# A selective-scan block: end states by transposes on TensorE, the last position's product on VectorE

### Which function is being tuned?

```python
x = x + mamba(layernorm(x))
x = x + int8_matmul(layernorm(x), rhs)

# in mamba, per chunk of 128 positions (D_INNER = 1024, D_STATE = 16)
xi, z = split(x @ in_proj_w.T)
xc = silu(conv1d(xi)); xp = xc @ x_proj_w.T
delta = softplus(xp[..., 0:1] * dt_w + dt_b)
Bp, Cp = xp[..., 1:17], xp[..., 17:]
A_bar = exp(delta[..., None] * A)
A_cum = exp(minimum(cumsum(log(maximum(A_bar, EPS))), LOG_CLAMP))
wcum = cumsum(BX / maximum(A_cum_shifted, EPS))
h_chunk = A_cum * wcum / maximum(A_bar, EPS) + h[:, None] * A_cum
y = einsum('bls,blds->bld', Cp, h_chunk) + D_param * xc
h = h_chunk[:, -1]                      # carried into the next chunk
out = (y * silu(z)) @ out_proj_w.T
```

### What does the change do?

TensorE transposes the 8 blocks of `hend` against a 16x16 identity, in place of multiplying them with the selection. The column for the last position is gone with it, and so are `clast`, its transposition, its half of the copy to `ct`, and `last_marks`. C of the last position now comes from `proj` by a transfer that spreads one row of 16 values over 128 partitions. VectorE multiplies it, less one, with the transposed end states (`fix_parts`, 128 partitions x 8 x 16), adds up over the 16 states (`fix_sum`), and multiplies with the gate as before. The order of the slots is unchanged.

```diff
+            def load_c_end(t):
+                wait(front_act, at(FRONT_ACT, t, "proj"))
+                if t.shift(-2) is not None:
+                    wait(end_dve, at(END_DVE, t.shift(-2), "fix_parts"))
+                sp.dma_start(c_end[t.parity][:, :],
+                             proj[P - 1:P, 1 + NS:NPROJ].unsqueeze(1).to_broadcast([1, P, NS])).then_inc(c_end_loaded, 16)
...
+                    if s == 9 and more:
+                        load_c_end(nxt)
...
             def front_proj(t):
                 if prev is not None:
                     act.wait_ge(front_dve, at(FRONT_DVE, prev, "dt_lin"))
+                    act.wait_ge(c_end_loaded, 16 * t.n)
...
             def front_ct(t):            # TensorE
-                pe.wait_ge(front_dve, at(FRONT_DVE, t, "c_last"))
-                nc.tensor.transpose(fbank[0:NS, 0:P], crow[t.parity][:, :], ident[:, :])
-                nc.tensor.transpose(fbank[0:NS, P:2 * P], clast[:, :], ident[:, :]).then_inc(front_pe, 1)
+                pe.wait_ge(front_dve, at(FRONT_DVE, t, "c_rows"))
+                nc.tensor.transpose(fbank[0:NS, 0:P], crow[t.parity][:, :], ident[:, :]).then_inc(front_pe, 1)
...
             def end_hT(t):
                 for k in range(KI):
-                    last = nc.tensor.matmul(ends[:, k, :], hend[t.parity][:, k * P:(k + 1) * P], ct[t.parity][:, 1, P - NH:],
-                                            start=True, stop=True)
+                    last = nc.tensor.transpose(ends[:, k, :], hend[t.parity][:, k * P:(k + 1) * P], ident[0:NS, 0:NS])
...
             def front_rows(t):          # VectorE
-                nc.vector.scalar_tensor_tensor(out=clast[:, :], in0=c, scalar=last_row, in1=last_marks[:, :],
-                                               op0=ALU.mult, op1=ALU.add).then_inc(front_dve, 1)
...
             def end_h(t):
                 dve.wait_ge(gate_row_loaded, GATE_ROW * (t.n + 1))
+                dve.wait_ge(c_end_loaded, 16 * (t.n + 1))
                 nc.vector.tensor_reduce(hm[:, 0:1], ends[:, :, 1:NS], AX.XY, ALU.max, apply_absolute_value=True).then_inc(end_dve, 1)
-                nc.vector.tensor_tensor(fix_gated[:, :], ends[:, :, NS], gate_last[:, :], ALU.mult).then_inc(end_dve, 1)
+                nc.vector.scalar_tensor_tensor(out=fix_parts[:, :, :],
+                                               in0=c_end[t.parity][:, :].unsqueeze(1).to_broadcast([P, KI, NS]),
+                                               scalar=-1.0, in1=ends, op0=ALU.add, op1=ALU.mult).then_inc(end_dve, 1)
+                dve.wait_ge(end_dve, at(END_DVE, t, "fix_parts"))
+                done(nc.vector.tensor_reduce(fix_sum[:, :], fix_parts[:, :, :], AX.X, ALU.add),
+                     end_dve, at(END_DVE, t, "fix_sum"))
+                nc.vector.tensor_tensor(fix_gated[:, :], fix_sum[:, :], gate_last[:, :], ALU.mult).then_inc(end_dve, 1)
```

More of the change, by code:

```diff
@@ L25 @@
 NPROJ = 2 * NS + 1
-NH = NS + 1
 GATE_ROW = 16 * KI
@@ L50 @@
 NORM_PE = ("xnT",)
-FRONT_DVE = ("halo_in", "tap0a", "tap1a", "tap2a", "tap0b", "tap1b", "tap2b", "halo_out", "b_rows", "c_rows", "c_last", "dt_lin", "under", "poly",
+FRONT_DVE = ("halo_in", "tap0a", "tap1a", "tap2a", "tap0b", "tap1b", "tap2b", "halo_out", "b_rows", "c_rows", "dt_lin", "under", "poly",
              "log1p", "delta", "dx")
@@ L56 @@
 FRONT_POOL = ("skip",)
-END_DVE = ("gate", "habs", "fixg", "flag", "fixed", "x2", "stats", "mean_var", "var_eps", "square", "refine", "rstd",
+END_DVE = ("gate", "habs", "fix_parts", "fix_sum", "fixg", "flag", "fixed", "x2", "stats", "mean_var", "var_eps", "square", "refine", "rstd",
            "xn2", "amax", "scale", "inv", "scaled", "out")
@@ L142, in mamba_block @@
         not_last = sb("not_last", [P, 1])
-        last_marks = sb("last_marks", [P, NS])
         keep = sb("keep", [P, PAIRS])
@@ L164, in mamba_block @@
         proj = sb("proj", [P, NPROJ])
-        clast = sb("clast", [P, NS])
+        c_end = [sb(f"c_end{i}", [P, NS]) for i in range(2)]
         gate = [sb(f"gate{i}", [P, DI]) for i in range(2)]
@@ L168, in mamba_block @@
         brow = [sb(f"brow{i}", [P, NS]) for i in range(2)]
-        ct = [sb(f"ct{i}", [NS, 2, P]) for i in range(2)]
+        ct = [sb(f"ct{i}", [NS, P]) for i in range(2)]
         delta = [sb(f"delta{i}", [P, DI]) for i in range(2)]
@@ L193, in mamba_block @@
         gate_last = sb("gate_last", [P, KI])
+        fix_parts = sb("fix_parts", [P, KI, NS])
+        fix_sum = sb("fix_sum", [P, KI])
         fix_gated = sb("fix_gated", [P, KI])
@@ L225, in mamba_block @@
         eblocks4 = ebank[:, :].rearrange("p (k t) -> p k t", t=P)
-        ends = ebank[:, 0:KI * NH].rearrange("p (k j) -> p k j", j=NH)
+        ends = ebank[:, 0:KI * NS].rearrange("p (k j) -> p k j", j=NS)
         conv_loaded = sem("conv_loaded")
@@ L267, in mamba_block @@
         carry_in = sem("carry_in")
+        c_end_loaded = sem("c_end_loaded")
         state_full = sem("state_full")
@@ L388, in load_gate_row @@
                         .then_inc(gate_row_loaded, 16)
+            def load_c_end(t):
[4 more added lines that the diff above has]
+                             proj[P - 1:P, 1 + NS:NPROJ].unsqueeze(1).to_broadcast([1, P, NS])).then_inc(c_end_loaded, 16)
             def body(t, more, more2):
                 prev, nxt = t.shift(-1), t.shift(1)
+                if prev is None:
+                    load_c_end(t)
                 if prev is not None:
@@ L438, in _ @@
             nc.gpsimd.memset(hfirst[:, :], 0.0)
-            nc.gpsimd.memset(last_marks[:, :], 0.0)
             for column, value in ((square_bias, SQUARE_BIAS), (below, -JOIN), (above, 1.0 + JOIN), (ln_join, 0.0),
@@ L454, in _ @@
             nc.gpsimd.affine_select(out=tri_upto[:, :], in_=ones[:, :], compare_op=ALU.is_ge, fill=0.0, base=0,
-                                    pattern=[[1, P]], channel_multiplier=-1)
-            nc.gpsimd.affine_select(out=last_marks[:, :], in_=last_marks[:, :], compare_op=ALU.not_equal, fill=1.0, base=NH - P,
-                                    pattern=[[-1, NS]], channel_multiplier=1).then_inc(consts_pool, 1)
+                                    pattern=[[1, P]], channel_multiplier=-1).then_inc(consts_pool, 1)
             pool.wait_ge(consts_pool, 2)
-            nc.gpsimd.affine_select(out=last_marks[:, :], in_=last_marks[:, :], compare_op=ALU.not_equal, fill=-1.0, base=1 - P,
-                                    pattern=[[0, NS]], channel_multiplier=1).then_inc(consts_pool, 1)
-            pool.wait_ge(consts_pool, 3)
             def skip(t):
@@ L712, in front_ct @@
                 if earlier is not None:
-                    act.wait_ge(end_pe, at(END_PE, earlier, "hT"))
                     act.wait_ge(carry_logs, carry_at(earlier))
-                evacuate(t, "ct", ct[t.parity][:, :, :], fbank[0:NS, 0:2 * P].rearrange("s (a t) -> s a t", a=2))
+                evacuate(t, "ct", ct[t.parity][:, :], fbank[0:NS, 0:P])
             def front_total(t, h):
@@ L906, in _ @@
         def _(pe):
-            pe.wait_ge(consts_pool, 3)
+            pe.wait_ge(consts_pool, 2)
             def consts_turned():
@@ L992, in front_total @@
                                  start=True, stop=True).then_inc(front_pe, 1)
-            emptied = {"hT": (end_dve, END_DVE, "fixg"), "flag": (end_dve, END_DVE, "flag"), "yT0": (end_act, END_ACT, "yT0"),
+            emptied = {"hT": (end_dve, END_DVE, "fix_parts"), "flag": (end_dve, END_DVE, "flag"), "yT0": (end_act, END_ACT, "yT0"),
                        "yT1": (end_act, END_ACT, "yT1"), "attn": (end_dve, END_DVE, "x2"),
@@ L1198, in done @@
                 dve.wait_ge(s, value)
-            dve.wait_ge(consts_pool, 3)
+            dve.wait_ge(consts_pool, 2)
             nc.vector.tensor_copy(ident_bf[:, :], ident[:, :])
@@ L1434, in finish @@
                         stand(dve)
-                        nc.vector.tensor_scalar(csel[:, :], ct[t.parity][:, 0, :], ident[0:NS, s:s + 1],
+                        nc.vector.tensor_scalar(csel[:, :], ct[t.parity][:, :], ident[0:NS, s:s + 1],
                                                 keep[0:NS, bass.ds(t.p, 1)], ALU.mult, ALU.mult)
```

### What did one profiled run look like?

One profiled execution on the slowest core, in us unless ns is written; L12 is line 12 of the kernel. 1 busy time (PEld: TensorE's weight loads), 2 busy tenths in 40 slices (PEclk: granted clock), 3 DMA queues, 4 the chain that ended last, 5 costly groups with the idle time before them and its releaser, 6 DMA issues. The chain is left out here.

```text
span 5698.1 us, 66627 instructions
## 1 busy us (share of the span) xinstructions
PE 5579.6 (98%) x16152; PEld 2641.1 (46%) x16152; DVE 5337.9 (94%) x7057; ACT 3731.3 (65%) x4615; POOL 2463.4 (43%) x2139
## 2 busy tenths in 40 slices
PE   8999999999999999999999999999999999999998
PEld 3444444444444444444444444444444444444443
DVE  7999999999999999999999999999999999999997
ACT  5666666666666666666666666666666666666664
POOL 3444444444444444444444444444444444444443
PEclk9999999999999999999999999999999999999998
DMA  2212112122121121221211212212112122121120
GB/s 70 19 14 19 18 18 19 17 16 20 15 19 18 15 21 17 16 20 15 19 18 15 20 15 18 20 15 19 17 16 21 15 18 20 15 19 17 16 19 12
DMA packets 158545, 106.68 MB, mean 19 GB/s; under 512 B 121024, under 2 KB 121024, under 8 KB 158016
## 3 DMA queue, kind: packets, MB, share of 16 engines
q1 hardware_dynamic: 158016, 100.71, 19.3%
HBM read 42.63 MB, written 16.78 MB: 10 GB/s over the span
## 5 line engine op out<-in xcount | busy, mean ns | idle before, releaser
L496 POOL TENSOR_SCALAR room<-total,limit 128x1024 f32<-128x1024 f32 x1024 | 1190.5, 1163 | 3140.1 <-DVE conv L1266 498.0
L754 ACT ACTIVATE decay<-cum,neg_a 128x1024 f32<-128x1024 f32 x1024 | 1137.5, 1111 | 1451.5 <-PE cum L1068 1445.4
L1078 PE MATMUL state<-sources,tri_upto 128*128 128x512 f32 x4096 | 1955.0, 600 | 60.6 <-DVE term L1415 60.6
L1068 PE MATMUL cum<-step,tri_before 128*128 128x512 f32 x4096 | 1925.0, 592 | 0.1
L1415 DVE SCALAR_TENSOR_TENSOR term<-state,crow,decay 128x1024 f32<-128x1024 f32 x1024 | 1313.3, 1283 | 220.1 <-PE state L1078 208.8
L1425 DVE TENSOR_TENSOR acc<-acc,term 128x1024 f32<-128x1024 f32 x1024 | 1347.5, 1316 | 0.2
L1402 DVE SCALAR_TENSOR_TENSOR sources<-cum,brow,dx 128x1024 f32<-128x1024 f32 x1024 | 1306.0, 1275 | 7.5 <-ACT cum L770 7.5
L1068 PEld LDWEIGHTS cum<-step,tri_before 128*128 128x128 f32 x4096 | 773.6, 190 | 951.0 <-issue 933.3
L770 ACT ACTIVATE cum<-room,pos_a 128x1024 f32<-128x1024 f32 x1024 | 1143.6, 1117 | 98.3 <-POOL room L496 85.4
L1078 PEld LDWEIGHTS state<-sources,tri_upto 128*128 128x128 f32 x4096 | 747.7, 190 | 910.5 <-issue 847.0
L485 POOL TENSOR_SCALAR step<-delta,limit 128x1024 f32<-128x1024 f32 x1024 | 1144.5, 1118 | 43.3 <-DVE delta L1317 43.3
(11 more groups left out here) (127 smaller groups left out, 3643.1 us busy)
## 6 DMA issues: line engine op xcount, KB each, us to landing
hfirst<-hrows SPq DMA_DIRECT2D x496, 64.0 KB, 3.9
xt<-in_x SPq DMA_DIRECT2D x64, 256.0 KB, 2.8
hrows<-term SPq DMA_DIRECT2D x1024, 4.0 KB, 1.7
xres<-in_x SPq DMA_DIRECT2D x64, 256.0 KB, 2.8
out_x<-xres SPq DMA_DIRECT2D x64, 256.0 KB, 2.2
gate_last<-gate SPq DMA_DIRECT2D x512, 0.5 KB, 2.1
hrows<-hrows SPq DMA_DIRECT2D x64, 64.0 KB, 2.3
win<-in_w_in SPq DMA_DIRECT2D x2, 1024.0 KB, 9.1
```

What stands on the lines that cost most here:

```text
L496: nc.gpsimd.tensor_scalar(room[:, :], total[:, :], limit[:, s:s + 1], 0.0, ALU.min, ALU.max).then_inc(limited, 1)
L754: nc.scalar.activation(decay[s % 4][:, :], cum[s % 2][:, :], ACT.Exp, scale=neg_a[:, s:s + 1]).then_inc(decay_ready, 1)
L1068: last = nc.tensor.matmul(cum[s % 2][:, cols], tri_before[:, :], step[s % 2][:, cols], start=True, stop=True)
L1078: last = nc.tensor.matmul(state[:, cols], tri_upto[:, :], source[s % 2][:, cols], start=True, stop=True)
```

### How long did it take before?

| what | value |
|---|---|
| median of three runs | 5702.53 us |
| profiled execution, its own time | 5699.83 us |
| its span | 5698.1 us |
| TensorE (PE) busy | 5579.6 us, 98% |
| VectorE (DVE) busy | 5337.9 us, 94% |
| ScalarE (ACT) busy | 3731.3 us, 65% |
| GpSimd (POOL) busy | 2463.4 us, 43% |
| VectorE idle before the term (L1415) until the state matmul (L1078) | 208.8 us in 381 waits |
| TensorE idle before the state matmul (L1078) until the term (L1415) | 60.6 us in 134 waits |
| mean granted TensorE clock | 0.995 |

### What happened to the run time?

The kernel needs nearly the same time, 0.3% less.

The kernel took 5687.58 us after the change (median of six runs, 5681.92 to 5690.53) against 5702.89 us before in the same session (5701.85 to 5705.2). The ratio is 0.997, with a 95% interval from 0.996 to 0.998: 15.3 us faster, or 0.27%. The forecast was 5697 us, in a range of 5680 to 5710 us.

A forecast was written before the change was run, and what follows sets the result against it. Neither engine alone was taken to set the pace; TensorE and VectorE hand over one state bank. VectorE's 0.80 us idle in slot 3, less about 0.70 us new work, left 0.1 us, 6 us over 64 tiles: 5697 us, range 5680 to 5710.

The forecast's parts named there:

- The size of the whole: Whole kernel: 0.1 us per tile over 64 tiles makes 6 us, giving 5697 us; within 0.2% had chance 0.60.
- a case that had been given 0.27: Whole kernel: the outcome of being faster by over 0.2%, chance 0.27.
- the new steps would fill the idle time: Slot 3, VectorE: about 0.70 us of new work fills nearly all of the 0.80 us idle before the next term.
- The size per tile: Slot 3: its term starts about 0.1 us earlier in each tile.
- the price of the two steps: Slot 3, VectorE: product 345 ns, sum 277 ns, some 40 ns for each of two waits; about 0.70 us together.
- TensorE's saving: Slot 3: eight transposes take about 1.0 us against 1.95 us for sixteen matmul passes; states come roughly 0.95 us earlier.
- TensorE's lead would turn into waiting: Slot 7: TensorE's remaining lead of some 0.85 us becomes more waiting for its term, on top of 0.28 us.
- The dropped clast work: Slot 9: the VectorE step (223 ns) counts nothing, as VectorE soon waits again; the dropped transpose saves TensorE about 0.1 us.
- The small extra transfer stays hidden: Transfer of the C row: has several slots of time and should cost nothing.

### Why was the prediction right, and where it was short?

**The main cause.** In slot 3 TensorE's state matmul and VectorE's own work run side by side, and the later one sets the next term. The transposes took TensorE's part from 1.89 to 0.59 us, and the two new VectorE steps (the product with the C row and its sum over the states) filled nearly all of the room that this opened. From the term of slot 2 to the term of slot 3 it took 5.95 us before and 5.81 us after. With the two steps left out it took 5.07 us and the kernel 5637.97 us, 59.8 us less than the kernel before of the same session. So the transposes opened 0.88 us per tile, the new steps took 0.74 us of it back, and 0.14 us was left. That is 8.7 us in 62 tiles, the largest part of the 15.3 us that the kernel gained.

**The size of the whole: short.** The forecast had a gain of 6 us and gave 0.60 to a change within 0.2%. The kernel gained 15.3 us, 0.27%, a case that had been given 0.27. The time still lies in the range of 5680 to 5710 us, but 6 to 7 us of the gain come from outside slot 3, for which the forecast had no term; that the range took them in is owed to its width.

**That the new steps would fill the idle time: right.** The forecast read the 0.80 us of idle time ahead of the term of slot 3 as the limit on what a faster TensorE could bring, and put the new VectorE work into it. Adding that work alone to the kernel before left the time where it was (ratio 1.0003, 0.9993 to 1.0012), with the idle time down from 0.80 to 0.16 us. Doing it twice in the kernel after made the median tile 0.65 us longer, the full length of the second pair.

**The size per tile: a little short.** The forecast had a gain of 0.80 less 0.70, about 0.1 us per tile. The term that was off is the price of the two steps. Where they were added to the kernel before they used 0.64 us of idle time, and a second pair in the kernel after cost 0.65 us; 0.80 less 0.65 is the 0.14 to 0.15 us that was measured. The forecast had taken 345 ns for the product from a convolution step with as many elements, but it was recorded at 281 ns, and even the convolution steps follow each other every 0.26 us (eight in a row took 2.18 us), as each starts before the recorded end of the one ahead. The 0.88 and 0.74 us above are both 0.08 to 0.09 us larger than idle time and price, and that goes with one thing in the traces: with the two steps gone, the term of slot 3 starts 0.07 us after the start of the short gating step ahead of it, where it starts 0.19 us after it in the kernel after. The runs do not show why.

**TensorE's saving: too low, without harm.** The forecast had about 0.95 us, with eight transposes at 1.0 us, sized from transposes of 128 columns. With 16 columns they held TensorE 0.59 us, and it saved 1.30 us. A 128x128 float32 transpose of this kernel is recorded at 275 ns and the next one starts 0.11 us after it; one with 16 rows and 16 columns is recorded at 211 ns and the next starts 0.06 us after it. The Trainium skill, "TensorE: Matmul & The Clock Gate", PE-mode transpose, gives about 275 ns for 128x128 in bf16 within a kernel. The float32 rows here have that figure, but the bf16 transposes of this kernel (L1055) are recorded at 220 ns, so for bf16 the trace differs, and the measured figure decides. The larger saving changed nothing in the tile, as VectorE was the later engine anyway: the lead of 1.30 us was down to 0.14 us at slot 7.

**That TensorE's lead would turn into waiting: right, but not where.** Its waits for the term rose from 60.6 to 95.3 us in total. The forecast put all of it at slot 7. There the median wait rose from 0.29 to 0.69 us, but VectorE held TensorE from slot 4 on: a wait of 0.12 us is new at slot 4, and in slots 4 to 6 the state matmul starts 0.15 us after the end of the term ahead, where it was 1.01, 0.78 and 0.63 us before.

**The dropped clast work: right as far as the tile goes.** The forecast counted nothing for the VectorE step and the transpose that make `clast`. With that work alone left out of the kernel before the tile took 87.50 us against 87.51, and the kernel had a ratio of 0.9994 (0.9984 to 1.0003).

**The small extra transfer stays hidden: right.** The transfer of the C row landed 3.4 us after its issue (median), and VectorE had no idle time ahead of the first step that needs it (0.0 us in all).

**The end of the kernel: left out of the sum.** Behind the last tile there is little left for the end states to overlap with, so the faster ones count there, and they run at the lower level of the clock: the granted clock was 0.50 (1.2 GHz) from 5662.8 to 5679.6 us before and from 5647.5 to 5661.0 us after. Timeline of the kernel before, the last end states and what waits for them:

```profile
5666.62 3.56 PE L1014 MATMUL ebank<-ct,hrows 16*128 16x17 f32 x16 [1.40 <-DMA hrows<-hrows]
...
5670.72 1.08 PE L1026 MATMUL ebank<-ident,xcT 128*128 128x128 f32 x4 [0.54 <-DVE fix_gated L1347]
```

And of the kernel after:

```profile
5651.55 1.00 PE L1020 MATMUL ebank<-ident,hrows 16*128 16x16 f32 x8 [1.19 <-DMA hrows<-hrows]
...
5653.54 1.09 PE L1031 MATMUL ebank<-ident,xcT 128*128 128x128 f32 x4 [0.99 <-DVE fix_parts L1351]
```

From the start of the end states to the next transposes it took 4.10 us and then 1.99 us: 2.1 us gained. Another 0.7 us is the output projection behind them (9.43 us and 8.71 us), during which the clock rose to 1.00 in both; whether the change has a part in that is not shown. From the last term's start to the end of the span it took 37.5 us before and 34.6 us after, 2.9 us less. In the four other kernels it was 38.1 and 38.5 us with the matmuls, 34.5 and 36.6 us with the transposes. So of the 15.3 us, 8.7 us are slot 3 and some 2 to 3 us the end.

The other 4 us or so were not settled. Neither the start nor the slow tiles can be counted to the change. The first term began at 66.4 us before and at 65.0 us after, and between 64.4 and 66.2 us in the four other kernels, whichever form of the changed work they had. The tiles that took longer than the median one added 19 us in the profile of before and 15 us in that of after (61 tiles), and 14 to 26 us in the other four. Executions of one kernel differ by as much: the kernel before took 5692.82 to 5706.08 us in one session.

### What carries over to other kernels?

Where two engines meet at one buffer, an engine's saving is worth at most the other's idle time at that meeting, and work moved to the other engine eats the same room. So price both from that slot: here a TensorE saving of 1.30 us per tile and a VectorE cost of 0.74 us met at a slack of 0.88 us and left 0.14 us. Price short steps by the time from the start of one to the start of the next, and not by their recorded lengths: here 0.26 us where 345 ns was recorded. Ask also what the change does behind the last tile, where the slack of the slots is gone: some 2 to 3 us here. The same added steps were free before and cost 44 to 50 us after, so the value of moving such steps to another slot has to be judged anew once the faster engine is in place.

### What did the runs show of the hardware?

- A float32 matmul of this kernel is recorded as two instructions per call, and a float32 transpose as one: 1024 against 512 rows for 8 calls in 64 tiles. On the same stationary data (16x128) the 16 matmuls with 17 columns held TensorE for 1.89 us, the 8 transposes with 16 columns for 0.59 us: less than a third, not half. One matmul instruction followed the other after 0.11 us, one transpose the other after 0.06 us, at a granted clock of 1.00.
- A VectorE step that does not wait for the one ahead starts before that one's recorded end: `fix_parts` started 0.20 us after the start of `hm`, which took 0.28 us. One that waits for it started 0.03 us after its end (2966.80 + 0.28 to 2967.11). The printed idle time can therefore fall short of what a removal frees: 0.80 us were printed ahead of the term of slot 3, and 0.88 us went when TensorE was made faster and the two steps were left out.
- The product read the end states from PSUM with a broadcast operand and was recorded at 281 ns, less than the 345 ns of the convolution step with as many elements. The difference is smaller from start to start: 0.31 us from the product to the sum that waits for it, 0.26 us from one convolution step to the next.
